# A graph network on one core: the first layer's product put ahead of its sum over neighbours

## The chip, the cores and the metric

The kernel runs on one core of a Trainium2 chip. The metric is device time of one launch in microseconds (us). The kernel before takes 2505.34 us (median of three runs, 2504.49 to 2506.42). The engines are named as the profile names them: PE (TensorE), DVE (VectorE), ACT (ScalarE), POOL (GpSimd) and SP (SyncE, which issues most DMAs here).

## The reference

There are 3125 nodes with 256 features, and 50,000 weighted edges sorted by destination. Four layers follow one another; each is added to its input and normalized by row. What the change touches is the first:

```
support  = x @ W0                                  # 3125x256 by 256x256
messages = edge_weight[:, None] * support[dst]     # 50,000 x 256
x = layernorm(x + segment_sum(messages, src, 3125) + b0)
```

With A[dst, src] the matrix of summed edge weights, the sum is `A.T @ (x @ W0)`, which is also `(A.T @ x) @ W0`. The second and third layer (`L1`, `L2`) also sum weighted neighbours with the same matrix, followed by products, in the third with batch norms. The fourth (three rounds) takes a maximum over neighbours. All is float32.

## The kernel before

Nodes are padded to 25 tiles of 128 (`NT`), put together in five groups of five tiles (`NG`, `GT`), 640 nodes (`GC`) each. The dense matrix A (3200 x 3200, float32) lies in DRAM. It is zeroed first; then the edges are scattered into it in 392 steps of 128 edges (POOL, `scatter`, L599: one indirect DMA per step). Where several edges share a cell, PE and DVE have added their weights beforehand (`turn_keys`, L1659; `sum_step`, L1674; `compare`, L877; `set_place`), two steps at a time, in 196 rounds: this edge stage runs ahead of the scatter. Behind the scatter POOL runs `leave_edges` (L658, 392 more indirect DMAs), which prepares the fourth layer.

The edges are sorted, so the rows of A fill from the top. The scatter is cut into 14 blocks of 28 steps (`BLOCKS`). `block_done` (POOL) reports a block four steps into the next one; the last is reported as soon as it has landed. SP reads from `need_i` how many blocks each of the six entries of `GROUPS0` (tiles 0-4, 5-9, 10-14, 15-19, 20-22, 23-24 of A's rows) waits for, and then loads that group's tiles of A, 128 x 640 (320 KB each), column group by column group, into the five slots of `a_ring` (L478).

Layer 0 (125 tiles of A): ACT rounds each tile to PE's one-pass float format into `hi_ring` (L1461) and the tile of x beside it (L1462); DVE subtracts to get the rest into `lo_ring` (`split0`, L983); PE makes the three products high x high, high x low, low x high with x as the weights and A moving, in 12 matmuls of 320 columns per tile (`aggregate0`, L1749 to L1753). So the sums come out turned, features by nodes. DVE adds each group's sums to `AT` (`add_group`, L975). Only then come the products with W0 (`dense0`, L1762, two float32 matmuls per node tile), and DVE adds x and b0, takes mean and variance, and scales (`take_layer`, `sum_layer`, `reciprocals`, `norm_layer`); the last two column groups of that are done inside the start of layer 1. Before all that DVE has made the low part of x (`low_part`, L1014, L1015).

Layers 1 and 2 use the same scheme of parts (`high_parts`, `split`, `aggregate`, L1724 to L1728), all loads of A anew (L486). Layer 1's first column group starts once the normalized x of all nodes is coming. After layer 2, DVE's `take_list` waits for what `leave_edges` left, and everything behind it (`list_ends`, the fourth layer) starts from there.

Of the kernel before, what the change touches and what calls it, by code (L numbers as in the profile page):

```python
# [26 lines left out]
PIECE = GC // 2  # L27
WIDE = 2
VIEW = WIDE + 2
BLOCKS, RUN = 14, 14  # L30
# [44 lines left out]
def build(nc, src_steps, dst_steps, w_steps, src_flat, dst_flat, w_flat, x, W0, b0, W1L, b1L, eps, W1, b1, g1, be1,  # L75
# [11 lines left out]
    with ExitStack() as ctx:  # L87
# [23 lines left out]

        acc = HT

        X_LO = [one_pass(f"x_lo{n}", buf, [P, NT, D]) for n, buf in enumerate(("xT", "XA", "XB"))]
# [3 lines left out]
        g_ring, s_ring = rings[:, 0:RING, :], rings[:, RING:2 * RING, :]  # L118

# [181 lines left out]
        scattered = [sem(f"scattered{b}") for b in range(BLOCKS)]  # L301
# [3 lines left out]
        blocks_done, need_ready, y0_out = sem("blocks_done"), sem("need_ready"), sem("y0_out")  # L305
        reach_ready, flag_ready = sem("reach_ready"), sem("flag_ready")
        a_in = [sem(f"a_in{j}") for j in range(GT)]
        a_used = sem("a_used")
# [40 lines left out]
        Z = {"L0": 0, "L1": 1, "prep": 2}  # L349
# [13 lines left out]
        def bank0(g, c, k):  # L363

            other = (NG * g + c) % 2 if g < len(GROUPS0) - 1 else 0
            return bank[4 * other + k]
# [53 lines left out]
        def _(sp):  # L420
# [137 lines left out]
        def _(pool):  # L558
# [36 lines left out]
            def scatter(t):  # L595

                if t % GROUP == 0:
                    pool.wait_ge(placed, t // GROUP + 1)
                pool.indirect_dma_start(out=A, out_offset=bass.IndirectOffsetOnAxis(ap=place_i[:, t:t + 1], axis=0),  # L599
                                        in_=total[:, t:t + 1], in_offset=None).then_inc(scattered[t // CB], 16)  # L600

            def scatter_serially():
# [5 lines left out]
                def step(t, b, i):  # L608
# [23 lines left out]
                    while n:  # L632
# [13 lines left out]
                                            in_=one[:, 1:2], in_offset=None, compute_op=ALU.add).then_inc(scattered[b], 16)  # L646
                    hold(pool, "pool", scattered[b], 16 * i + 16)
# [101 lines left out]
            def block_done(b):  # L749
                pool.wait_ge(scattered[b], 16 * CB)  # L750
                pool.sem_inc(blocks_done, 1)
# [23 lines left out]
        def _(v):  # L775
# [190 lines left out]
            def add_group(g, c):  # L966

                v.wait_ge(a_used, GT + tile0(g, c, GROUPS0[g][-1]) + 1)
                for f in range(FH):
                    for o in range(2):  # L970
                        at = c * GC + o * PIECE
                        y, sofar = bank0(g, c, 2 * f + o)[:, 0:PIECE], AT[:, f, at:at + PIECE]
                        if g:
                            v.wait_ge(y0_out, 4 * (NG * (g - 1) + c) + 2 * f + o + 1)
                            v.tensor_tensor(sofar, y, sofar, ALU.add).then_inc(y0_out, 1)  # L975
                        else:
                            v.tensor_copy(sofar, y).then_inc(y0_out, 1)

            def split0(g, c, ks):
                for k in ks:  # L980
                    n = tile0(g, c, k)
                    v.wait_ge(hi_ready, n + 1)
                    v.tensor_tensor(lo_ring[:, n % GT, :], a_ring[:, n % GT, :], hi_ring[:, n % GT, :].bitcast(F32), ALU.subtract  # L983
                                    ).then_inc(split_ready, 1)
# [15 lines left out]
            def split(layer, c, k, js=range(GT)):  # L1000

                for j in js:
                    hold(v, "dve", hi_ready, (layer * NT + NG * c + k) * GT + j + 1)
# [3 lines left out]
            def low_part(ch, c, layer):  # L1007
# [4 lines left out]
                else:  # L1012
                    x_rows = (XA, XB)[layer][:, bass.ds(c * GT, GT), :]
# [13 lines left out]
            def reciprocals(ch, n):  # L1027

                for j in range(GT):
                    last = v.bn_aggr(mv[:, j, :], stats[:, j, :])  # L1030
                last.then_inc(var_ready, 1)
                hold(v, "dve", sd_ready, n + 1)
                ch.link(v.reciprocal(rstd[:, :], sd[:, :]))

# [28 lines left out]
            def take_layer(c, layer, y=tmp):  # L1063
                dst = lambda j: y[:, j, :]
                if layer == 0:
                    take(c, "L0", tile(XA, c), dst)
                else:
                    take(c, "L1", lambda j: rows["b1L"][0][:, :], dst)

            def sum_layer(ch, c, layer, y=tmp):  # L1070
                flat_y = y[:, :, :].rearrange("p t d -> p (t d)")
                if layer == 0:
                    ch.link(v.tensor_tensor(y[:, :, :], y[:, :, :], row_group("b0"), ALU.add))
                else:
                    ch.link(v.scalar_tensor_tensor(out=flat_y, in0=flat_y, scalar=0.0, in1=tiles(XB, c).rearrange("p t d -> p (t d)"),
                                                   op0=ALU.max, op1=ALU.add))
                statistics(ch, lambda j: y[:, j, :])

            def norm_layer(c, layer, y=tmp):
                if layer == 0:  # L1080
                    scale_rows(lambda j: y[:, j, :], tile(XB, c)).then_inc(x_ready, 1)
# [8 lines left out]
            for c in range(NG):  # L1090
                low_part(straight(), c, 0)
            before_this = None
            for g in range(len(GROUPS0)):
                for c in range(NG):

                    ahead = 2 if c else 0
                    split0(g, c, GROUPS0[g][:ahead])
                    if before_this is not None:
                        add_group(*before_this)
                    split0(g, c, GROUPS0[g][ahead:])  # L1100
                    before_this = (g, c)
# [905 lines left out]
```

## Time and profile before

| | |
|---|---|
| median of three runs | 2505.34 us |
| profiled execution, its own time | 2512.55 us |
| its span, first to last instruction | 2511.0 us |
| PE, PEld (weight load) busy | 2043.8, 1542.7 us |
| DVE, ACT, POOL busy | 1641.4, 687.8, 1468.3 us |

Busy times are taken from one execution. A matmul's end is modelled, so neighbouring matmuls overlap in the record: what a matmul costs in a stream is read from the distance of starts. A wait in brackets is the time for which the engine had been idle, and what ended it.

### The profile page before, as it was taken

The page shows a single profiled execution, that of the slowest core. Times are in us where ns is not written, and L with a number is a line of the kernel's source. Part 1 is how long each engine was busy: PE and PEld are TensorE (multiplying, and loading weights), DVE is VectorE, ACT ScalarE, POOL GpSimd, SP SyncE. Part 2 cuts the span into 40 slices and gives each one's busy share as a digit, 9 for nine tenths or more (in the row PEclk, how much of TensorE's full clock was granted, in tenths as well). Part 3 has the DMA queues.
Part 4 walks back from the last instruction along what each step waited for, and adds up shares of the span by engine and source line. Part 5 has one row for each costly group of instructions (what it writes and reads, how often), then busy time and mean ns, then how long its engine had stood idle before and what let it go on. Part 6 is the DMA issues. An engine that isn't in the chain of part 4 may idle for free. (4 is left out here: it accounts for less than half of the span.)

```text
span 2511.0 us, 35717 instructions
## 1 busy us (share of the span) xinstructions
PE 2043.8 (81%) x12221; PEld 1542.7 (61%) x12221; DVE 1641.4 (65%) x3099; ACT 687.8 (27%) x1395; POOL 1468.3 (58%) x1439
## 2 busy tenths in 40 slices
PE   2979799174689999799987798778998888999994
PEld 1867699174588998788875554336654464544353
DVE  8999855143674445633345369995489974589776
ACT  0000055043145453445544332221210012010015
POOL 2777777777777777773037745774567323467111
PEclk9595599587899999899988899999999998999997
DMA  8770066043245554455540346985567533467302
GB/s 330 279 225 2 15 175 168 11 132 105 53 122 142 138 151 114 124 136 154 144 126 22 111 172 227 328 313 184 189 235 268 182 104 125 165 229 253 126 26 68
DMA packets 168079, 387.58 MB, mean 154 GB/s; under 512 B 50269, under 2 KB 74951, under 8 KB 164716
## 3 DMA queue, kind: packets, MB, share of 16 engines
q1 hardware_dynamic: 114764, 320.30, 39.1%
q0 software_dynamic: 53152, 65.14, 9.5%
q8 instruction: 97, 1.59, 0.3%
q14 instruction: 66, 0.54, 0.1%
HBM read 256.02 MB, written 129.29 MB: 153 GB/s over the span
## 5 line engine op out<-in xcount | busy, mean ns | idle before, releaser
L1876 PE MATMUL bank<-o_ring,h_parts 128*128 128x392 bf16 x3600 | 668.8, 333 | 75.2 <-DVE XA L1221 44.1
L1876 PEld LDWEIGHTS bank<-o_ring,h_parts 128*128 128x128 bf16 x3600 | 330.8, 99 | 389.1 <-issue 99.7
L683 POOL DMA_INDIRECT rings<-pool_in,list_src x408 | 402.9, 987 | 284.5 <-DVE rings L1233 166.4
L1221 DVE TENSOR_TENSOR XA<-bank,XA 128x784 f32<-128x784 f32 x480 | 461.3, 968 | 119.3 <-PE bank L1876 118.7
L658 POOL DMA_INDIRECT places_and_list<-il_val,il_idx x392 | 438.3, 1118 | 135.3 <-issue 130.0
L599 POOL DMA_INDIRECT adjacency<-total,place_i x392 | 400.6, 1022 | 146.5 <-issue 118.2
L1004 DVE TENSOR_TENSOR lo_ring<-a_ring,hi_ring 128x640 fp32r<-128x640 f32 x250 | 204.2, 826 | 261.8 <-ACT x_hi_ring L1435 256.7
L1724 PE MATMUL bank<-hi_ring,x_hi_ring 128*128 128x320 f32 x1000 | 235.3, 317 | 27.8 <-DVE lo_ring L1004 23.4
L1429 ACT ACTIVATE hi_ring<-a_ring 128x640 fp32r<-128x640 f32 x250 | 184.3, 737 | 219.8 <-DMA a_ring<-adjacency 199.7
L1726 PE MATMUL bank<-lo_ring,x_hi_ring 128*128 128x320 f32 x1000 | 232.2, 314 | 0.0
L1728 PE MATMUL bank<-hi_ring,x_lo 128*128 128x320 f32 x1000 | 231.7, 314 | 0.0
L1461 ACT ACTIVATE hi_ring<-a_ring 128x640 fp32r<-128x640 f32 x125 | 92.0, 736 | 505.3 <-DMA a_ring<-adjacency 505.2
L877 DVE TENSOR_SCALAR same_key<-bank,keyE 128x384 bf16<-128x384 f32 x392 | 215.6, 609 | 8.4 <-PE bank L1659 7.9
L1749 PE MATMUL bank<-hi_ring,x_hi_ring 128*128 128x320 f32 x500 | 119.5, 321 | 123.6 <-DVE lo_ring L983 121.8
L1233 DVE SCALAR_TENSOR_TENSOR rings<-rings,seg 128x256 f32<-128x256 f32 x408 | 194.6, 477 | 27.2 <-DMA rings<-pool_in,list_src 8.8
L983 DVE TENSOR_TENSOR lo_ring<-a_ring,hi_ring 128x640 fp32r<-128x640 f32 x125 | 101.3, 824 | 165.9 <-ACT x_hi_ring L1462 164.1
L1659 PE MATMUL bank<-ident,keyE 128*128 128x128 f32 x784 | 188.4, 386 | 11.2 <-DVE w_before L868 6.4
L1724 PEld LDWEIGHTS bank<-hi_ring,x_hi_ring 128*128 128x128 f32 x1000 | 170.7, 193 | 33.0 <-DVE x_lo L1015 18.6
L1556 ACT ACTIVATE h_parts<-h_rest 128x256 bf16<-128x256 f32 x75 | 30.8, 416 | 536.9 <-DVE h_rest L1253 536.9
L704 POOL DMA_INDIRECT a_ring<-running_max,end_row x75 | 71.7, 955 | 173.8 <-PE bank L1944 159.3
L1726 PEld LDWEIGHTS bank<-lo_ring,x_hi_ring 128*128 128x128 f32 x1000 | 171.4, 192 | 0.0
L1728 PEld LDWEIGHTS bank<-hi_ring,x_lo 128*128 128x128 f32 x1000 | 171.2, 192 | 0.0
(281 smaller groups left out, 2974.7 us busy)
## 6 DMA issues: line engine op xcount, KB each, us to landing
a_ring<-adjacency SPq DMA_DIRECT2D x375, 320.0 KB
running_max<-rings SPq DMA_DIRECT2D x102, 512.0 KB, 3.4
adjacency<-AT SPq DMA_DIRECT2D x25, 1600.0 KB, 6.4
o_ring<-picks SPq DMA_DIRECT2D x50, 784.0 KB, 5.7
o_ring<-places SPq DMA_DIRECT2D x25, 784.0 KB, 5.9
picks<-o_ring SPq DMA_DIRECT2D x25, 784.0 KB, 5.1
rings<-pool_in,list_src POOLq DMA_INDIRECT x408, 4.2
pool_in<-AT SPq DMA_DIRECT2D x10, 640.0 KB, 3.3
```

Source lines behind the costliest of these rows:

```text
L599: pool.indirect_dma_start(out=A, out_offset=bass.IndirectOffsetOnAxis(ap=place_i[:, t:t + 1], axis=0), in_=total[:, t:t + 1], in_offset=No ...
L658: pool.indirect_dma_start(out=IL, out_offset=bass.IndirectOffsetOnAxis(ap=il_idx[:, t:t + 1], axis=0), in_=il_val[:, t:t + 1], in_offset=N ...
L683: pool.indirect_dma_start(out=g_ring[:, u, :], out_offset=None, in_=H[l], in_offset=bass.IndirectOffsetOnAxis(ap=list_src[:, t:t + 1], axis=0)
L877: v.tensor_scalar(same_key[:, t % EQS, :], key_rows[i % 2][:, u * P:(u + 3) * P], key[:, t:t + 1], None, ALU.is_equal).then_inc(eq_ready, 1)
L1004: v.tensor_tensor(lo_ring[:, j, :], a_ring[:, j, :], hi_ring[:, j, :].bitcast(F32), ALU.subtract).then_inc(split_ready, 1)
L1221: v.tensor_tensor(run, got, run, ALU.max).then_inc(chunk_free, 1)
L1233: v.scalar_tensor_tensor(out=s_ring[:, u, :], in0=s_ring[:, (u - 1) % RING, :], scalar=seg[:, r:r + 1], in1=g_ring[:, u, :], op0=ALU.min, ...
L1659: last = pe.transpose(key_rows[i % 2][:, u * P:(u + 1) * P], keyE[:, c].to_broadcast([P, P]), ident[:, :])
L1724: pe.matmul(bank[2 * f + o][:, 0:PIECE], x_hi, a_hi[o], start=first, stop=False)
L1726: pe.matmul(bank[2 * f + o][:, 0:PIECE], x_hi, a_lo[o], start=False, stop=False)
L1728: last = pe.matmul(bank[2 * f + o][:, 0:PIECE], x_lo, a_hi[o], start=False, stop=final)
L1876: last = pe.matmul(out[o], h_parts[:, m % H_SLOTS, part, f * P:(f + 1) * P], o_ring[:, m % O_SLOTS, cols[o]], start=l < 2 and part == 0 an ...
```

## The change

Layer 0 is computed in the other order: `x @ W0` first, A times that second.

- In the edge stage, from round 118 on, every third round gets two transposes of a tile of x (`turn_x0`) and two rounds later its product with W0 (`multiply_x0`, two float32 matmuls). ACT takes both out of PSUM, the second into `XW` (in the room of `xT`).
- A tile of A is loaded as before, but used as it is: `aggregate0` takes 128 x 128 pieces of it, float32, as PE's weights and 256 columns of `XW` as the moving operand. Five float32 matmuls per tile of A. Sums come out by node, 1280 columns for a column group, in three PSUM banks, two sets alternating (`strip0`). b0 is added by a matmul with a row of ones in group 3 (25 float32 matmuls in all).
- The rounding on ACT, `split0` and `low_part` of layer 0 on DVE, and `dense0` are gone. `add_group` is one DVE instruction per column group and group of tiles, which adds x in the first.
- A second ring of five slots (`a_ring_b`, in the room of `rings`) makes ten tiles of A on chip; SP waits for a slot's previous use only from the eleventh tile on.
- Mean, variance and scaling of layer 0 run in the last group's loop, for all five column groups, before layer 1 starts; layer 1's start has none of them left inside.
- The scatter is cut into 28 blocks of 14 steps, with four semaphores in turn.

```diff
-BLOCKS, RUN = 14, 14
+BLOCKS, RUN = 28, 7
+S_TURNS = 4
+        XW, sums0 = by_node(xT), by_node(AT)
...
+        BIASED = 3
+        FIRST_X = 118
+        X_TURNS = {FIRST_X + 3 * t: t for t in range(NT)}
+        X_PRODUCTS = {FIRST_X + 3 * t + 2: t for t in range(NT)}
...
-                        sp.wait_ge(a_used, n + 1)
-                        sp.dma_start(a_ring[:, n % GT, :], A_rows[k * P:(k + 1) * P, c * GC:(c + 1) * GC]).then_inc(a_in[n % GT], 16)
+                        if n >= SLOTS0:
+                            sp.wait_ge(a_used, GT + n - SLOTS0 + 1)
+                        sp.dma_start(slot0(n), A_rows[k * P:(k + 1) * P, c * GC:(c + 1) * GC]).then_inc(a_in0[n % SLOTS0], 16)
...
             def add_group(g, c):
                 v.wait_ge(a_used, GT + tile0(g, c, GROUPS0[g][-1]) + 1)
...
+                sofar = tiles(sums0, c).rearrange("p t d -> p (t d)")
+                if g:
+                    v.wait_ge(y0_out, NG * (g - 1) + c + 1)
+                    v.tensor_tensor(sofar, strip0(g, c), sofar, ALU.add).then_inc(y0_out, 1)
+                else:
+                    v.tensor_tensor(sofar, strip0(g, c), tiles(XA, c).rearrange("p t d -> p (t d)"), ALU.add).then_inc(y0_out, 1)
...
             for g in range(len(GROUPS0)):
                 for c in range(NG):
...
+                    add_group(g, c)
+                    if g == len(GROUPS0) - 1:
+                        if c:
+                            inverses(straight(), ln("L0", c - 1))
+                            norm_layer(c - 1, 0)
+                        v.wait_ge(y0_out, NG * g + c + 1)
+                        statistics(straight(), tile(sums0, c))
+                        variances()
...
+            def turn_x0(t):
...
+                for f in range(FH):
+                    last = pe.transpose(bank[6][:, f * P:(f + 1) * P], XA[:, t, f * P:(f + 1) * P], ident[:, :])
+                last.then_inc(x_made, 1)
+            def multiply_x0(t):
...
+                pe.wait_ge(x_kept, 2 * t + 1)
+                for f in range(FH):
+                    last = pe.matmul(bank[7][:, 0:D], x_turned[:, t % 2, f, :], W0s[:, f, :], start=f == 0, stop=f == FH - 1)
+                last.then_inc(x_made, 1)
...
             def aggregate0(g, c):
+                if NG * g + c >= 2:
+                    pe.wait_ge(y0_out, NG * g + c - 1)
                 ks = GROUPS0[g]
+                for j in range(GT):
+                    out = strip0(g, c)[:, j * D:(j + 1) * D]
+                    if g == BIASED:
+                        pe.matmul(out, row0[:, :], rows["b0"][0][:, :], start=True, stop=False)
+                    for k in ks:
+                        n = tile0(g, c, k)
+                        if j == 0:
...
+                            pe.wait_ge(a_in0[n % SLOTS0], 16 * (n // SLOTS0 + 1))
+                        last = pe.matmul(out, slot0(n)[:, j * P:(j + 1) * P], XW[:, k, :],
+                                         start=k == ks[0] and g != BIASED, stop=k == ks[-1])
+                        if j == GT - 1:
+                            last.then_inc(a_used, 1)
...
             pe.wait_ge(x_ready, 1)
             turn(tile_of(XB, 0), 0, TP["L1"])
+            pe.wait_ge(y0_out, NG * len(GROUPS0))
             aggregate(0, 1)
```

## Rows read from the trace of the kernel before

**Rows 1.** Instructions by line, whole span: count | busy us, mean ns | idle before.
```profile
L599 POOL DMA_INDIRECT adjacency<-total,place_i x392 | 400.6, 1022 | 146.5 <-issue 118.2 <-DVE place_i L887 23.7 <-DMA adjacency<-total,place_i 4.2
L1749 PE MATMUL bank<-hi_ring,x_hi_ring 128*128 128x320 f32 x500 | 119.5, 321 | 123.6 <-DVE lo_ring L983 121.8 <-DVE AT L975 1.8
L983 DVE TENSOR_TENSOR lo_ring<-a_ring,hi_ring 128x640 fp32r<-128x640 f32 x125 | 101.3, 824 | 165.9 <-ACT x_hi_ring L1462 164.1
```

**Rows 2.** Stretches: busy us of PE, PEld, DVE, ACT, POOL; PE clock, DMA share, GB/s.
```profile
150.00:175.00 25.00, 19.29 (x216) 16.00 (x214) 24.59 (x59) 0.00 (x0) 17.15 (x18) 0.86 0.88 245
250.00:275.00 25.00, 23.56 (x200) 21.00 (x200) 23.66 (x55) 0.00 (x0) 18.90 (x21) 0.50 0.02 1
325.00:350.00 25.00, 25.00 (x173) 25.00 (x172) 14.41 (x23) 14.30 (x28) 19.67 (x18) 1.00 0.72 187
450.00:475.00 25.00, 0.00 (x0) 0.00 (x0) 0.86 (x3) 0.00 (x0) 18.90 (x21) 0.53 0.02 0
```

**Rows 3.** Timeline behind the scatter: start us, us, engine, line, operation [idle before].
```profile
582.37 0.96 POOL L599 DMA_INDIRECT adjacency<-total,place_i  x1 [0.30 <-issue]
...
587.93 48.55 SPq L478 DMA_DIRECT2D a_ring<-adjacency  x24
592.18 0.74 ACT L1461 ACTIVATE hi_ring<-a_ring 128x640 fp32r<-128x640 f32 x1 [35.79 <-DMA a_ring<-adjacency]
...
594.22 0.87 PE L1749 MATMUL bank<-hi_ring,x_hi_ring 128*128 128x320 f32 x2 [34.90 <-DVE lo_ring L983]
...
698.35 0.53 PE L1724 MATMUL bank<-hi_ring,x_hi_ring 128*128 128x320 f32 x2 [0.95 <-issue]
```

**Rows 4.** Timeline of POOL and DVE, three places: scatter steps beside DVE.
```profile
297.73 1.49 DVE L1015 TENSOR_TENSOR x_lo<-XA,x_lo 128x1280 fp32r<-128x1280 f32 x1
298.12 1.96 POOL L599 DMA_INDIRECT adjacency<-total,place_i  x1 [0.30 <-issue]
...
559.36 1.68 DVE L975 TENSOR_TENSOR AT<-bank,AT 128x320 f32<-128x320 f32 x4 [2.12 <-PE bank L1753]
560.90 0.96 POOL L599 DMA_INDIRECT adjacency<-total,place_i  x1 [0.30 <-issue]
```

**Rows 5.** Timeline of PE: float32 matmuls in a stream; one-pass ones after idling.
```profile
986.73 1.03 PE L1762 MATMUL bank<-W1Ls,AT 128*128 128x256 f32 x4
987.60 1.03 PE L1762 MATMUL bank<-W1Ls,xT 128*128 128x256 f32 x4
...
594.89 0.74 PE L1751 MATMUL bank<-lo_ring,x_hi_ring 128*128 128x320 f32 x2
595.42 0.74 PE L1753 MATMUL bank<-hi_ring,x_lo 128*128 128x320 f32 x2
```

**Rows 6.** Timeline of DVE, end of the edge stage.
```profile
287.72 2.26 DVE L877 TENSOR_SCALAR same_key<-bank,keyE 128x384 bf16<-128x384 f32 x4 [0.24 <-PE bank L1659]
...
292.20 0.17 DVE L887 TENSOR_TENSOR place_i<-moved,keyE 128x8 int32<-128x8 f32 x1
```

**Rows 7.** DVE: a group by line, and its timeline at the end of layer 0.
```profile
L1221 DVE TENSOR_TENSOR XA<-bank,XA 128x784 f32<-128x784 f32 x480 | 461.3, 968 | 119.3 <-PE bank L1876 118.7
...
675.84 1.73 DVE L1024 BATCH_NORM_STATS2 stats<-tmp 128x6 f32<-128x256 f32 x5
678.62 0.19 DVE L1033 RECIPROCAL rstd<-sd 128x5 f32<-128x5 f32 x1 [0.57 <-ACT sd L1408]
678.85 1.70 DVE L1042 TENSOR_SCALAR XB<-tmp,mv,rstd 128x256 f32<-128x256 f32 x5
695.90 0.83 DVE L1014 CAST x_lo<-XB 128x1280 fp32r<-128x1280 f32 x1
696.76 1.49 DVE L1015 TENSOR_TENSOR x_lo<-XB,x_lo 128x1280 fp32r<-128x1280 f32 x1
```

**Rows 8.** Timeline: PE in layer 1's first column group; POOL at the list.
```profile
722.46 0.87 PE L1724 MATMUL bank<-hi_ring,x_hi_ring 128*128 128x320 f32 x2 [6.28 <-DVE lo_ring L1004]
...
1287.92 0.55 POOL L669 DMA_DIRECT2D places<-idx_b  x1 [126.81 <-DVE idx_b L930]
```

More of the change, by code:

```diff
@@ L1002, in split @@
                 for j in js:
-                    hold(v, "dve", hi_ready, (layer * NT + NG * c + k) * GT + j + 1)
+                    hold(v, "dve", hi_ready, ((layer - 1) * NT + NG * c + k) * GT + j + 1)
                     v.tensor_tensor(lo_ring[:, j, :], a_ring[:, j, :], hi_ring[:, j, :].bitcast(F32), ALU.subtract).then_inc(split_ready, 1)
@@ L1012, in low_part @@
                 else:
-                    x_rows = (XA, XB)[layer][:, bass.ds(c * GT, GT), :]
+                    x_rows = XB[:, bass.ds(c * GT, GT), :]
                 ch.link(v.tensor_copy(lo, x_rows))
@@ L1063, in take_layer @@
             def take_layer(c, layer, y=tmp):
[L1064 to L1068, printed above, removed]
+                take(c, "L1", lambda j: rows["b1L"][0][:, :], lambda j: y[:, j, :])
             def sum_layer(ch, c, layer, y=tmp):
                 flat_y = y[:, :, :].rearrange("p t d -> p (t d)")
[L1072 to L1076, printed above, removed]
+                ch.link(v.scalar_tensor_tensor(out=flat_y, in0=flat_y, scalar=0.0, in1=tiles(XB, c).rearrange("p t d -> p (t d)"),
+                                               op0=ALU.max, op1=ALU.add))
                 statistics(ch, lambda j: y[:, j, :])
@@ L1080, in norm_layer @@
                 if layer == 0:
[L1081 removed]
+                    scale_rows(tile(sums0, c), tile(XB, c)).then_inc(x_ready, 1)
                 else:
@@ L1089, in _ @@
             v.wait_ge(il_zeroed, 16 * 5)
-            for c in range(NG):
-                low_part(straight(), c, 0)
-            before_this = None
             for g in range(len(GROUPS0)):
                 for c in range(NG):
[L1096 to L1101, printed above, removed]
-                    if g == len(GROUPS0) - 1 and c >= 2:
-                        take_layer(c - 2, 0)
-                        sum_layer(straight(), c - 2, 0)
-                        reciprocals(straight(), ln("L0", c - 2))
-                        norm_layer(c - 2, 0)
-            for layer in range(1, 3):
-                split(layer, 0, 0, EARLY)
-                if layer:
-                    done = layer - 1
-                    if done:
-                        evacuate(NG - 1, done)
-                    else:
-                        add_group(len(GROUPS0) - 1, NG - 1)
+                    add_group(g, c)
[5 more added lines that the diff above has]
+                        statistics(straight(), tile(sums0, c))
+                        variances()
+            for layer in range(1, 3):
+                done = layer - 1
+                if done:
+                    split(layer, 0, 0, EARLY)
+                    evacuate(NG - 1, done)
                     take_layer(NG - 2, done)
                     take_layer(NG - 1, done, tmp_b)
+                else:
+                    inverses(straight(), ln("L0", NG - 1))
+                    norm_layer(NG - 1, 0)
+                    split(layer, 0, 0, EARLY)
                 low_part(straight(), 0, layer)
@@ L1122, in _ @@
                 split(layer, 0, 1)
-                if layer:
+                if done:
                     sum_layer(straight(), NG - 2, done)
@@ L1128, in _ @@
                 split(layer, 0, 2)
-                if layer:
+                if done:
                     sum_layer(straight(), NG - 1, done, tmp_b)
@@ L1426, in high_parts @@
                 for j in js:
-                    hold(act, "act", a_in[j], 16 * (layer * NT + NG * c + k + 1))
+                    hold(act, "act", a_in[j], 16 * (LOADS0 + (layer - 1) * NT + NG * c + k + 1))
                     act.activation(hi_ring[:, j, :], a_ring[:, j, :], ACT.Copy)
@@ L1766, in nodes @@
                 return B[:, f, bass.ds(c * GC + j * P, P)]
-            def dense0(c):
-                pe.wait_ge(y0_out, 4 * (NG * (len(GROUPS0) - 1) + c + 1))
-                for j in range(GT):
-                    product(c, "L0", [(nodes(AT, c, j, f), W0s[:, f, :]) for f in range(FH)], j)
             def dense1(c):
```

121 lines of the change are left out of this document (54 added, 67 removed).

## The prediction

> **What bounds the kernel now.** First the groups by line, then the stretches, then the timeline where PE waits longest. The scatter is 392 steps on POOL, 400.6 us busy [rows 1]; PE's first matmul of layer 0 idles 123.6 us, behind DVE's rests [rows 1]. The stretches say what for: between 325 and 350 us PE works without a gap (173 one-pass matmuls in 25 us, 0.145 us each, granted clock 1.00), and between 450 and 475 us it does nothing, while POOL goes on scattering [rows 2]. So PE is ahead of the scatter and waits for blocks of A. The last step starts at 582.37 us, SP issues the next loads at 587.93, the first tile is there at 592.18, PE starts at 594.22, and layer 1's sums at 698.35 [rows 3]. With 14 blocks, tiles 20 to 22 end at 94% of the edges (2944 of 3125 nodes), which is 13.2 blocks, so they wait for the 14th as tiles 23 and 24 do: 25 of 125 tiles, all of W0's products for them and the normalizing stand in the 104 us from 594 to 698. That stretch is what the change can shorten. Ahead of it lie PE's idle time and the scatter; behind it everything follows in order.
>
> **The scatter.** A step lasts 0.96 us with 0.30 between steps where DVE reads PSUM (560.90, beside L975 at 559.36), and 1.96 us beside DVE's L1015 from SBUF to SBUF (298.12) [rows 4]. 392 steps of 0.96 are 376 us; 24 of the 400.6 [rows 1] are held up by DVE's rests and low parts (L983, L1014, L1015), which all go. What DVE does instead beside the scatter is 25 additions with one operand in PSUM, like L975. So the last step starts at 582.4 - 24 = 558 us. The Trainium skill (SBUF — State Buffer, "SBUF: two separate sides") has it that DVE takes the ports it shares with GpSimd in a two-port mode or with two SBUF inputs, and that the other then waits; by it the additions out of PSUM hold nothing, and the whole 24 us are won; had they held the ports as well, 25 x 0.5 = 12 us of them would stay. The row of L975 agrees.
>
> Smaller blocks: tiles 20 to 22 now need 27 of 28 blocks, reported four steps into the last, 9 steps before its end: 558 - 9 x 1.26 = 547 us. From issue to the first tile 4.25 us (587.93 to 592.18 [rows 3]), so PE may begin group 4 at 551. Fourteen more reports and reads of a register on POOL have no row; I take them at nothing, since a report waits for steps issued 5 us earlier; at 0.3 us each (the gap between steps) they would be 4 us.
>
> **The edge stage gets longer.** It ends at 292.2 us; near its end DVE waits for PE's keys 0.24 us in every four comparisons (two rounds) [rows 6], and PE's clock is 0.50 (0.86 at 150 us) [rows 2]: the two are evenly matched. Each of 25 node tiles adds two transposes and two float32 matmuls. In a stream, four float32 instructions of 256 columns (two matmuls, each recorded as two) take 0.87 us at full clock (986.73 to 987.60 [rows 5]), 0.435 us a matmul, so a node tile is 0.87 plus about 0.25, or double that at the lower level (1.2 for 2.4 GHz). Less the slack of three rounds, 0.36 us, that is 19 us in all at the upper level and 47 at the lower; none if PE's waits swallow it. I take 30, as both levels occur here: end at 322 us. The scatter does not feel it, being paced by POOL. ACT's 50 copies lie beside; ACT is idle there [rows 2].
>
> **PE in layer 0.** One tile of A: 5 x 0.435 = 2.18 us instead of 12 x 0.145 = 1.74. This is PE's loss, and it must come out of its idle time. Bounds: a one-pass matmul of 256 columns would be 0.116 us (0.145 x 256/320 [rows 2]), which would only save 3 us of the tail, as group 4 isn't there before 551; the lower clock gives 0.87. I take 0.435: the rows of L1762 have the same weights (128 x 128 float32, new ones for each matmul) and the same 256 columns. The skill (FP8 and Floating Point Precision, "TensorE Precision Notes") counts four passes for true float32: 5 x 4 x 256 columns against 12 x 320, a third more, which speaks against the change. It would give 2.13 us a tile at 2.4 GHz, 6 us less over all tiles than my row.
>
> Groups 0 to 3: 500 matmuls and 25 for b0, 228 us, plus 2 for the start at the lower clock, as at 594 us (two one-pass matmuls in 0.53 us, 594.89 to 595.42 [rows 5], for 0.29 at full clock). 322 + 230 = 552 us, as good as the 551 at which group 4 is there. Group 4: 75 x 0.435 = 33, to 585. Group 5 is loaded by then (scatter's end 558 + 5.6 + 4.3 = 568); its first column group, 10 matmuls, ends at 589. Loads: 320 KB per 2.18 us are 150 GB/s; 187 were moved between 325 and 350 us [rows 2].
>
> **DVE's tail.** PE needs 4.35 us per column group here, DVE more. Its addition has 1280 elements: 968 ns for 784 out of PSUM [rows 7] scales to 1.58, the same size in SBUF took 1.49; 1.5. Statistics and aggregation: 675.84 to 678.62 less 0.57 of waiting, 2.2; reciprocal to scaling 0.23; scaling 1.75 [rows 7]. First column group 3.7, four more 5.7 each: 26.5 us, then the last root, reciprocal and scaling, 2.5: 29. Before PE can start layer 1 DVE still splits two tiles (2 x 0.82 [rows 1]) and makes a low part, 695.90 to 698.25 [rows 7]: 33 us behind 589, 622. PE has been waiting by then and starts at the lower clock: 2 us. Turning x on PE and ACT lies beside DVE.
>
> **Layer 1's first column group** loses the two normalizations inside it: the wait of 6.28 us [rows 8] and the slow start behind it, 8 us together.
>
> **The list.** POOL waits 126.81 us for DVE before it stores the places [rows 8]; with DVE 82 us earlier and POOL 24 us earlier, 69 remain. So all behind moves along.
>
> **Sum.** Layer 1 at 624 for 698.35: 74 us; 8 more: 82. The profiled execution took 2512.55 us (span 2511.0 and 1.5 around it), 7.2 above the median of the runs; 2430.5 there is 2423 by the median.
>
> **Rivals.** (A) PE is late: the edge stage grows by 50 us rather than 30, or PE drops to its lower level between groups. Each us above 30 is a us of the end; 50 gives 2443. For it: clock 0.50 late in that stage [rows 2]; against it: 0.86 earlier in the same stage.
>
> (B) The scatter isn't freed, or small blocks and the heavier loading cost it what it wins. Then group 4 starts at 582.4 - 11 + 4 = 575, 23 us later: 2446. Against it the rows of L975.
>
> (C) Slower: float32 matmuls in the stage run at the lower level throughout, since their stream is broken by waits for tiles. 525 x 0.87 = 457 from 322 gives 779, groups 4 and 5 to 853, layer 1 at 886: 188 - 8 = 180 us more than before, 2685. It decides from 0.57 us a matmul on: layer 1 then starts at 706, which the 8 us make up. Against it: clock 1.00 in the stretch from 325 us, under waits for tiles of the same kind.
>
> (D) It does more than I count: if the edge stage swallows the x products and DVE's tail runs at PE's 4.35 us per group, 5 to 8 us of the tail go and layer 1's start gains a little more: 2411.
>
> (E) It does nothing for the end, because the list or another wait takes over; the 69 us left on POOL speak against it.
>
> **Chances.** Forecast 0.63, A 0.16, B 0.09, C 0.04, D 0.07, E 0.01. Range 2405 to 2448: from D to behind B. Less than 0.2% (5 us) either way is what a measurement here can't tell from no change. Faster 0.94, same 0.01, slower 0.05.
>
> **What would show it.** Layer 1's first matmul (L1724 before) near 624 us; the scatter's last step near 558, its steps 0.96 us beside DVE; the edge stage's end near 322; float32 starts 0.217 us apart per instruction; PE idle little before group 4, then in the tail; DVE's five rounds 5.7 us apart; no wait of 6 us in layer 1's first column group; POOL's wait before the places near 69 us. Wrong it is if PE is still in group 3 when the scatter ends, or if the tail takes over 45 us.

## The result, and the profile after

| | before | after |
|---|---|---|
| median (four runs each, side by side) | 2505.88 us | 2420.27 us |
| lowest, highest | 2504.49, 2512.66 | 2417.92, 2422.20 |
| ratio, 95% interval | | 0.9655 [0.9638, 0.9673] |
| profiled execution, its span | 2512.55, 2511.0 | 2422.2, 2420.7 |
| PE, DVE, POOL busy | 2043.8, 1641.4, 1468.3 | 2080.6, 1509.3, 1460.1 |

The medians differ by 85.6 us; 82 were forecast. The profiled executions differ by 90.3: that of before was 7 us above its median, that of after 2 us. Of the 90.3 us, 5.5 lie behind the storing of the places, in the list ends and the fourth layer, which the change doesn't touch.

First the groups by line of the kernel after (count, busy us and mean ns, idle before), which answer to [rows 1]; the adjacency's scatter is now L626, the sums of layer 0 L1781:

```profile
L626 POOL DMA_INDIRECT adjacency<-total,place_i x392 | 375.7, 958 | 147.2 <-issue 117.4 <-DVE place_i L914 24.1 <-DMA adjacency<-total,place_i 5.4
L1781 PE MATMUL bank<-xT,a_ring 128*128 128x256 f32 x650 | 149.5, 386 | 5.2 <-DMA a_ring<-adjacency 4.2 <-DVE eps L952 0.9
L1781 PE MATMUL bank<-xT,a_ring_b 128*128 128x256 f32 x600 | 137.5, 383 | 7.5 <-DMA a_ring_b<-adjacency 7.5
L999 DVE TENSOR_TENSOR AT<-bank,AT 128x1280 f32<-128x1280 f32 x25 | 37.2, 1487 | 195.0 <-PE bank L1781 195.0
```

The scatter's busy time is 24.9 us shorter, and PE's idle time in front of layer 0's sums fell from 123.6 us to 13. DVE now waits for PE there (195 us), not PE for DVE.

The same three stretches as in [rows 2] (PE, PEld, DVE, ACT, POOL busy; PE clock, DMA share, GB/s):

```profile
250.00:275.00 25.00, 20.88 (x221) 17.57 (x222) 21.44 (x52) 4.60 (x12) 18.90 (x21) 1.00 0.03 2
...
325.00:350.00 25.00, 25.00 (x118) 22.06 (x117) 3.68 (x3) 0.00 (x0) 18.95 (x20) 1.00 0.45 147
...
450.00:475.00 25.00, 18.41 (x86) 15.89 (x84) 2.98 (x2) 0.00 (x0) 18.93 (x20) 0.96 0.12 29
```

Where PE did nothing from 450 to 475 us it now works for 18.4 of 25 us; in the edge stage (first row) the granted clock is 1.00 where it was 0.50.

Then the timeline of the kernel after (start us, us, engine, line, operation, idle before), the answer to [rows 3] and the end of [rows 6]:

```profile
303.65 0.17 DVE L914 TENSOR_TENSOR place_i<-moved,keyE 128x8 int32<-128x8 f32 x1
304.17 12.72 PE L1781 MATMUL bank<-xT,a_ring 128*128 128x256 f32 x50 [0.91 <-DVE eps L952]
...
475.89 4.51 PE L1781 MATMUL bank<-xT,a_ring_b 128*128 128x256 f32 x10 [7.48 <-DMA a_ring_b<-adjacency]
...
542.95 2.23 SPq L505 DMA_DIRECT2D a_ring<-adjacency  x5
546.42 1.48 PE L1781 MATMUL bank<-xT,a_ring 128*128 128x256 f32 x4 [3.87 <-DMA a_ring<-adjacency]
558.38 0.95 POOL L626 DMA_INDIRECT adjacency<-total,place_i  x1 [0.30 <-issue]
585.82 1.49 DVE L999 TENSOR_TENSOR AT<-bank,AT 128x1280 f32<-128x1280 f32 x1 [2.83 <-PE bank L1781]
...
620.23 0.87 PE L1756 MATMUL bank<-hi_ring,x_hi_ring 128*128 128x320 f32 x2 [2.81 <-DVE x_lo L1032]
```

When the last scatter step starts, PE has been in group 4 for 12 us; before, it had 25 tiles still ahead of it. Layer 1 starts at 620.23 for 698.35: 78.1 us. The rest is behind it. PE's 6.28 us of waiting in layer 1's first column group [rows 8] has become 0.77, and the last row of [rows 8] stands at 1203.10 for 1287.92, 84.8 us earlier, with a wait of 52.46 us left on POOL. From there to the end of the span it is 1223.1 us before and 1217.6 after; over all profiles of this study that stretch takes 1211 to 1223 us, so a difference of a few us there says nothing.

```profile
641.60 0.53 PE L1756 MATMUL bank<-hi_ring,x_hi_ring 128*128 128x320 f32 x2 [0.77 <-DVE lo_ring L1021]
...
1203.10 0.54 POOL L696 DMA_DIRECT2D places<-idx_b  x1 [52.46 <-DVE idx_b L957]
```

Last DVE's tail, from the same timeline: two additions of the last group, and what lies between them.

```profile
595.74 1.46 DVE L999 TENSOR_TENSOR AT<-bank,AT 128x1280 f32<-128x1280 f32 x1
...
599.29 1.73 DVE L1041 BATCH_NORM_STATS2 stats<-AT 128x6 f32<-128x256 f32 x5
601.42 1.46 DVE L999 TENSOR_TENSOR AT<-bank,AT 128x1280 f32<-128x1280 f32 x1
602.80 0.18 DVE L1051 RECIPROCAL rstd<-sd 128x5 f32<-128x5 f32 x1
603.01 1.81 DVE L1064 TENSOR_SCALAR XB<-AT,mv,rstd 128x256 f32<-128x256 f32 x5
```

No line has a bracket: DVE doesn't wait in this round, and a round is 601.42 - 595.74 = 5.68 us. The tail is bound by DVE, as PE needs 4.3 us for the same column group.

### The profile page after: what moved, and what is told of

The parts are those of the page before. It is cut to its first block and busy times, and to the rows that moved or that the text cites. A ratio compares the mean times of both kernels' runs of the same rounds, so it can differ in the third digit from the quotient of the medians.

```text
span 2420.7 us, 35018 instructions
## 1 busy us (share of the span) xinstructions
PE 2080.6 (86%) x12071; PEld 1551.1 (64%) x12071; DVE 1509.3 (62%) x2844; ACT 579.2 (24%) x1195; POOL 1460.1 (60%) x1439
## 5 line engine op out<-in xcount | busy, mean ns | idle before, releaser
L685 POOL DMA_INDIRECT places_and_list<-il_val,il_idx x392 | 453.8, 1158 | 134.9 <-issue 128.6
L626 POOL DMA_INDIRECT adjacency<-total,place_i x392 | 375.7, 958 | 147.2 <-issue 117.4
L1021 DVE TENSOR_TENSOR lo_ring<-a_ring,hi_ring 128x640 fp32r<-128x640 f32 x250 | 204.1, 825 | 268.7 <-ACT x_hi_ring L1445 264.5
L1756 PE MATMUL bank<-hi_ring,x_hi_ring 128*128 128x320 f32 x1000 | 236.2, 318 | 20.6 <-DVE lo_ring L1021 14.2
L1439 ACT ACTIVATE hi_ring<-a_ring 128x640 fp32r<-128x640 f32 x250 | 184.4, 737 | 226.8 <-DMA a_ring<-adjacency 199.9
L904 DVE TENSOR_SCALAR same_key<-bank,keyE 128x384 bf16<-128x384 f32 x392 | 216.2, 611 | 18.7 <-PE bank L1670 18.6
L1670 PE MATMUL bank<-ident,keyE 128*128 128x128 f32 x784 | 169.8, 357 | 11.4 <-DVE w_before L895 6.5
L699 POOL DMA_INDIRECT list_ends<-list_pos,end_idx x136 | 133.5, 982 | 47.3 <-issue 43.8
L999 DVE TENSOR_TENSOR AT<-bank,AT 128x1280 f32<-128x1280 f32 x25 | 37.2, 1487 | 195.0 <-PE bank L1781 195.0
L1781 PE MATMUL bank<-xT,a_ring 128*128 128x256 f32 x650 | 149.5, 386 | 5.2 <-DMA a_ring<-adjacency 4.2
```

Of the source, the lines that this page charges most:

```text
L685: pool.indirect_dma_start(out=IL, out_offset=bass.IndirectOffsetOnAxis(ap=il_idx[:, t:t + 1], axis=0), in_=il_val[:, t:t + 1], in_offset=N ...
L904: v.tensor_scalar(same_key[:, t % EQS, :], key_rows[i % 2][:, u * P:(u + 3) * P], key[:, t:t + 1], None, ALU.is_equal).then_inc(eq_ready, 1)
L1021: v.tensor_tensor(lo_ring[:, j, :], a_ring[:, j, :], hi_ring[:, j, :].bitcast(F32), ALU.subtract).then_inc(split_ready, 1)
L1439: act.activation(hi_ring[:, j, :], a_ring[:, j, :], ACT.Copy)
L1756: pe.matmul(bank[2 * f + o][:, 0:PIECE], x_hi, a_hi[o], start=first, stop=False)
```

## The experiments

Each time stands beside runs of the kernel before on the same chip: 2507.39 us (13 runs) for e1 to e4, 2507.05 (9) for e5, b1, f1 and f2, 2507.11 (3) for g1 and g2, 2503.84 (9) for f3 and h2. The theory: the gain is what PE no longer does behind the scatter; it needs blocks of 14 steps (a group of tiles starts earlier), a scatter that DVE doesn't hold, ten slots for A, and the products of x out of the way. The main rivals: PE late (A), and a scatter not freed (B).

**The blocks: e1 (kernel after with the old blocks) and b1 (kernel before with the new ones).**

```diff
 e1, against after:
-BLOCKS, RUN = 28, 7
+BLOCKS, RUN = 14, 14
 b1, against before:
-BLOCKS, RUN = 14, 14
+BLOCKS, RUN = 28, 7
+S_TURNS = 4
```

> The changed kernel with the scatter in 14 blocks of 28 steps again. Theory (PE is ahead of the scatter, so when a group's rows are reported sets its start): tiles 20 to 22 wait for the last block, group 4 starts near 568 us instead of 546.4, layer 1 near 642 instead of 620.2, about 2442 us in all, 22 more. Rival (the new order alone carries the gain, and the blocks only move waits about): within 4 us of 2420.

> The kernel before with the scatter in 28 blocks of 14 steps, and nothing else of the change. Theory: group 4 is reported near 570 us rather than 586, its 15 tiles (27 us) are done when group 5 comes, layer 1 starts some 18 us earlier: 2487 us. Rival (the tail of normalizing sets layer 1's start, whatever the blocks): 2505.

e1 took 2445.19 us (2441.89 to 2448.19), ratio 0.975 [0.9728, 0.9772]: 25 us back (theory 22). b1 took 2486.06 (2484.53 to 2489.27), ratio 0.9913 [0.9893, 0.9933]: 21 us won without the rest (theory 18). PE's timeline in e1:

```profile
492.96 4.72 PE L1781 MATMUL bank<-xT,a_ring_b 128*128 128x256 f32 x10 [24.46 <-DMA a_ring_b<-adjacency]
...
567.57 9.50 PE L1781 MATMUL bank<-xT,a_ring 128*128 128x256 f32 x34 [7.73 <-DMA a_ring<-adjacency]
...
641.06 0.87 PE L1756 MATMUL bank<-hi_ring,x_hi_ring 128*128 128x320 f32 x2 [2.81 <-DVE x_lo L1032]
```

and in b1:

```profile
573.59 0.87 PE L1750 MATMUL bank<-hi_ring,x_hi_ring 128*128 128x320 f32 x2 [29.29 <-DVE lo_ring L984]
...
682.30 0.53 PE L1725 MATMUL bank<-hi_ring,x_hi_ring 128*128 128x320 f32 x2 [0.95 <-issue]
```

Group 4 starts 21 us later in e1 than in the kernel after and 20.6 us earlier in b1 than in the kernel before; layer 1 follows by 20.8 and 16.1, the storing of the places by 21.1 and 16.2; the few us more in the times lie behind it. The scatter's last step is at 558.05 us in e1 (558.38 after) and at 584.67 in b1 (582.37 before [rows 3]), so 14 more reports cost 0.3 to 2.3 us. About a quarter of the gain is the cut of the scatter alone. e1 also splits the rest: in it, as before the change, the last 25 tiles wait for the last block, and PE starts on them at 567.57 us for 594.22 [rows 3], 26.7 us earlier, nearly all of which is the scatter's earlier end (558.05 for 582.37). From there to layer 1 it is 73.5 us for 104.1, 30.6 us less. So of the 78.1 us by which layer 1 starts earlier, 26.7 come with the faster scatter, 30.6 from the shorter work behind it, and 20.8 from the smaller blocks.

**DVE beside the scatter: e2 and e3.** The kernel after with 115 additional subtractions of 128 x 640, of the size of the old `split0`, one for each tile of groups 0 to 4; in e2 both operands lie in SBUF, in e3 one lies in PSUM. What they write is not read.

```diff
+                    if g < len(GROUPS0) - 1:
+                        for i, _ in enumerate(GROUPS0[g]):
 e2:
+                            last = v.tensor_tensor(flat_XB(4 + 3 * i), flat_XB(0), flat_XB(1), ALU.subtract)
 e3:
+                            last = v.tensor_tensor(flat_XB(4 + 3 * i), flat_XB(0), bank[6][:, 0:P].unsqueeze(1).to_broadcast([P, GT, P]), ALU.subtract)
```

> The changed kernel with 115 subtractions of 128x640 float32 on DVE, both operands and the result in SBUF, beside the scatter (five per column group, groups 0 to 4); nothing reads them. Theory (the old subtractions held the scatter's steps): steps beside them last 1.0 to 1.6 us instead of 0.96, the scatter's last step moves from 558 to about 575 us, group 4 and all behind it by 17: about 2437 us. Rival (the scatter got faster for another reason, the loads or ACT's work): last step stays near 558, 2420 us.

> As the run before, with the second operand of the 115 subtractions in PSUM. Theory (only DVE work between SBUF and SBUF holds the scatter): steps stay at 0.96 us, last step near 558, 2420 us. Rival (any DVE work beside the scatter holds it): the same 17 us as with both operands in SBUF, 2437 us.

e2: 2431.41 us (2426.47 to 2434.94), ratio 0.9701 [0.9677, 0.9724], 11 more than the kernel after. e3: 2418.69 (2417.61 to 2425.58), ratio 0.9644 [0.9624, 0.9663], the same as after. The timeline of POOL and DVE, first in e2:

```profile
424.71 3.76 DVE L1115 TENSOR_TENSOR XB<-XB 128x640 f32<-128x640 f32 x5
425.65 1.44 POOL L626 DMA_INDIRECT adjacency<-total,place_i  x1 [0.30 <-issue]
427.39 1.17 POOL L626 DMA_INDIRECT adjacency<-total,place_i  x1 [0.30 <-issue]
428.87 0.96 POOL L626 DMA_INDIRECT adjacency<-total,place_i  x1 [0.30 <-issue]
...
572.21 1.17 POOL L626 DMA_INDIRECT adjacency<-total,place_i  x1 [0.31 <-issue]
```

and in e3:

```profile
424.87 3.74 DVE L1115 TENSOR_TENSOR XB<-XB,bank 128x640 f32<-128x640 f32 x5
425.08 0.96 POOL L626 DMA_INDIRECT adjacency<-total,place_i  x1 [0.30 <-issue]
426.35 0.96 POOL L626 DMA_INDIRECT adjacency<-total,place_i  x1 [0.30 <-issue]
427.61 0.96 POOL L626 DMA_INDIRECT adjacency<-total,place_i  x1 [0.30 <-issue]
```

The same DVE time, 3.75 us for five; only the place of one operand differs. Two steps of e2 are held for 0.48 and 0.21 us, no step of e3 is. The last step of e2 stands at 572.21 us, 13.8 later than in the kernel after, and its layer 1 starts 13.8 later too (634.06); the places are stored 10.9 later (1213.95), about what the medians show. So a held scatter moves all that is behind it. The 13.8 us are less than the 24.9 of before, since here five subtractions in a row hold two steps (0.69 us per five). In the kernel before they mostly stood one by one, and its trace has the rest:

```profile
420.31 1.44 POOL L599 DMA_INDIRECT adjacency<-total,place_i  x1 [0.30 <-issue]
422.05 1.55 POOL L599 DMA_INDIRECT adjacency<-total,place_i  x1 [0.31 <-issue]
423.90 0.96 POOL L599 DMA_INDIRECT adjacency<-total,place_i  x1 [0.30 <-issue]
```

The first two have a subtraction of L983 beside them (from 420.09 and 421.94 us), the third only L975. Over the whole scatter 55 steps beside L983 or the low parts (L1014, L1015) last longer than 0.98 us, by 24.7 us in all. Of the 280 steps without these lines beside them one does. Of these, 23 have ACT's rounding (L1461, L1462) beside them, and none of the 23 is held. In the kernel after it is one step of 392. The Trainium skill (SBUF — State Buffer, "SBUF: two separate sides") has it that an instruction of DVE with two SBUF inputs and one of GpSimd that reads SBUF shut each other out of a shared pair of ports; both traces agree on which instructions hold a step, and e3 shows that an operand in PSUM is enough to be rid of it. Rival B falls: the scatter is freed, and e1 has shown that the small blocks don't cost what that wins.

**The slots: e4**, the kernel after with one ring of five slots in use.

```diff
-SLOTS0 = 2 * GT
+SLOTS0 = GT
```

> The changed kernel with five slots for tiles of A instead of ten. Theory (a column group of sums keeps all its tiles until the last fifth of its matmuls, so with five slots the next tiles are only loaded then): five loads behind each other, 4.5 us to the first and 1.7 for each further one, come to some 18.7 us per column group of five tiles instead of 10.8, PE ends groups 0 to 3 near 690 us, layer 1 starts near 790, about 2590 us: slower than before the change. Rival (loads of 4.5 us hide behind 10.8 us of matmuls in any case): 2420 to 2430 us.

2499.45 us (2490.13 to 2505.92, 10 runs), ratio 0.9974 [0.9959, 0.9989]. Nearly the whole gain is gone, but the expectation was too high by 90 us. PE's timeline in e4 at two column groups:

```profile
365.64 1.47 PE L1781 MATMUL bank<-xT,a_ring 128*128 128x256 f32 x4 [1.37 <-DMA a_ring<-adjacency]
367.55 0.70 PE L1781 MATMUL bank<-xT,a_ring 128*128 128x256 f32 x2 [0.45 <-DMA a_ring<-adjacency]
368.67 10.14 PE L1781 MATMUL bank<-xT,a_ring 128*128 128x256 f32 x44 [0.42 <-DMA a_ring<-adjacency]
...
380.34 1.49 PE L1781 MATMUL bank<-xT,a_ring 128*128 128x256 f32 x4 [1.54 <-DVE AT L1001]
```

From one column group to the next 14.7 us (365.64 to 380.34), where 18.7 was expected and ten slots give 10.8. The five tiles of a column group are all used up to its last five matmuls, so a slot is free only there, and a tile takes about 4 us from issue to use (4.25 in [rows 3], 3.5 in the kernel after): an estimate of 10.8 + 4 = 15. The expectation had put the five loads behind each other; here PE's three waits come to 2.2 us (1.37, 0.45 and 0.42), so the loads lie beside each other. Layer 1 starts at 697.98 us, as before the change. With one ring the new order of the products, together with the freed scatter and the smaller blocks, gains next to nothing.

**The products of x: e5 and g2** (the same kernel twice), with the x work behind the edge stage.

```diff
-                if i in X_TURNS:
-                    turn_x0(X_TURNS[i])
-                if i in X_PRODUCTS:
-                    multiply_x0(X_PRODUCTS[i])
             sum_step(CH - 1)
+            for t in range(NT):
+                turn_x0(t)
+                multiply_x0(t)
```

> The changed kernel with the 25 tiles of x turned and multiplied by W0 one after the other behind the edge stage, not inside it. Theory (inside, they cost 11.5 us of the stage's end, and PE has 11.4 us of waits for blocks left before group 4): the edge stage ends near 292 again, PE starts its sums near 340 instead of 304, of these 36 us 11 are taken up by PE's waits, 25 reach the end: 2445 us. Rival (PE's start doesn't matter, since the scatter sets the end): 2420.

> The kernel with the products of x behind the edge stage once more, for a second profile: the first profiled execution took 2429.6 us, 12 below the median of its runs, with layer 1 starting at 633.9 us (13.7 later than in the changed kernel) and a clock of 0.63 to 1.00 in the edge stage. Theory: the other executions lose the 12 us before layer 1, because the edge stage has its clock at 0.50 to 0.70 all along, ends 8 to 12 us later than 286 us, and PE has no waits left that could take that up: layer 1 at 642 to 648 for a profiled execution near 2441. Rival: layer 1 starts near 634 in those too and the 12 us lie in the layers behind it.

e5: 2441.55 us (2429.58 to 2442.14, 5 runs), ratio 0.9736 [0.9716, 0.9756]; g2: 2441.21 (two runs), ratio 0.9745 [0.9711, 0.9779]. The first profile was of an execution 12 us below the others; g2 profiled one of the usual kind. Ends of the edge stage: 286.12 and 293.68 us; start of the sums and of layer 1:

```profile
336.17 10.96 PE L1780 MATMUL bank<-xT,a_ring 128*128 128x256 f32 x50
...
633.91 0.87 PE L1755 MATMUL bank<-hi_ring,x_hi_ring 128*128 128x320 f32 x2 [2.64 <-DVE x_lo L1032]
```

for e5, and for g2:

```profile
343.68 6.64 PE L1780 MATMUL bank<-xT,a_ring 128*128 128x256 f32 x30
...
641.46 0.87 PE L1755 MATMUL bank<-hi_ring,x_hi_ring 128*128 128x320 f32 x2 [2.64 <-DVE x_lo L1032]
```

From the sums' start to layer 1 it is 297.7 and 297.8 us, with no wait of PE for a block in between; in the kernel after it is 620.23 - 304.17 = 316.1. So by this difference the kernel after has 18.3 us of slack in layer 0, up to a start at 322.5 us, and past that each us by which PE starts later is a us of layer 1's start (from e5 to g2 7.51 and 7.55). This is rival A's mechanism, seen working; in the kernel after its point isn't reached. Of g2's theory the greater part held: its edge stage ran at 0.53 and 0.50 from 200 to 250 us, where e5's had 0.86 and 0.63, but at 0.81 in the next 25 us; it ended 7.6 us later, just under the 8 to 12 expected; and of the 11 us between the two profiled executions 7.5 lie before layer 1 (641.46 us, half a us under what was expected). By the storing of the places (1210.96 and 1223.45 us) 5 more had come in layers 1 and 2, where the theory had none.

**The clock in the edge stage: g1**, with the products of x in every second round, so that they end 28 rounds before the stage does.

```diff
-        X_TURNS = {FIRST_X + 3 * t: t for t in range(NT)}
-        X_PRODUCTS = {FIRST_X + 3 * t + 2: t for t in range(NT)}
+        X_TURNS = {FIRST_X + 2 * t: t for t in range(NT)}
+        X_PRODUCTS = {FIRST_X + 2 * t + 1: t for t in range(NT)}
```

> The changed kernel, with the products of x in every second round of the edge stage from round 118 on instead of every third, so that they end near round 168 of 196 and the stage's last 28 rounds have none. Theory: the x work itself is what holds the granted clock at 1.00 after 200 us (three kernels without it there show 0.50 to 0.86 in the 25-us stretches from 200 to 275 us, six with it 0.94 to 1.00). Then the stretch from 200 to 250 us shows 1.00 and the last stretches before the stage's end, from about 270 us on, fall to 0.50 to 0.86; the stage ends at 300 to 308 us. Rival: something else in the changed kernels holds the clock late in the stage, and the last stretches stay at 1.00 with the stage ending at 295 to 303. The time is 2420 plus or minus 5 by either, since the scatter is paced by POOL and the first four groups have 7 us of waiting in them.

2419.31 us (two runs), ratio 0.9657 [0.9617, 0.9698], the same time, as expected. Its stretches (the last columns are PE clock, DMA share, GB/s):

```profile
225.00:250.00 25.00, 22.62 (x230) 19.55 (x228) 20.43 (x47) 6.62 (x18) 18.90 (x21) 1.00 0.02 2
...
265.00:275.00 10.00, 8.68 (x91) 7.34 (x92) 8.31 (x20) 1.92 (x5) 7.56 (x9) 1.00 0.03 3
275.00:285.00 10.00, 8.51 (x82) 7.31 (x81) 9.69 (x24) 0.00 (x0) 7.62 (x8) 0.69 0.02 0
285.00:295.00 10.00, 7.21 (x87) 5.63 (x85) 9.93 (x24) 0.00 (x0) 7.66 (x8) 0.97 0.03 2
295.00:305.00 10.00, 8.33 (x76) 7.33 (x76) 9.38 (x23) 0.00 (x0) 7.65 (x8) 0.54 0.02 0
```

ACT's column shows the x work: it ends between 265 and 275 us, and with it the steady 1.00; the stage ends at 306 us, in the theory's 300 to 308. One stretch behind it is at 0.97: rounds without x run at either level, those with x, but for their first few us, at the upper one.

**Two steps further: f1 and f2.** In the kernel after, the end of layer 0 is 75 + 50 matmuls of tiles 20 to 24 and DVE's tail. f1 cuts those tiles into 20-21, 22 and 23-24, so that each waits only for the block it needs, and adds b0 in group 0, where PE isn't waited for. f2 also moves the normalizing of the last two column groups into layer 1, between the splits of its tiles.

```diff
-GROUPS0 = [range(0, 5), range(5, 10), range(10, 15), range(15, 20), range(20, 23), range(23, NT)]
+GROUPS0 = [range(0, 5), range(5, 10), range(10, 15), range(15, 20), range(20, 22), range(22, 23), range(23, NT)]
-        BIASED = 3
+        BIASED = 0
 f2, besides:
-                        if c:
+                        if 0 < c < NG - 1:
...
+                    inverses(straight(), ln("L0", NG - 2))
+                    for j in range(GT):
+                        split(layer, 0, 1, [j])
+                        scale_one(NG - 2, j)
```

> The changed kernel with group 4 cut in two (tiles 20 and 21; tile 22) and b0 added in group 0 instead of 3. Theory (from 546 us on PE has 25 tiles of 2.16 us left and is the bound up to the tail): tiles 20 and 21 are reported after 26 blocks, near 528 us, 10 tiles leave the stretch behind 546, group 5 starts when its rows are there (568) instead of 581: 13 us less, 2407. Rival (the tail on DVE or the scatter's end sets it already): 2420.

> The run before, and the normalizing of the last two column groups moved into layer 1's first column group, tile by tile between the splits. Theory (DVE's chain of 34 us ahead of layer 1 loses scaling, statistics and the wait for the root, 7 us, and the pieces of 0.35 us fit into DVE's waits of 0.9 us per tile): 7 us less again, 2400 us. Rival (they stall PE inside layer 1 as the old ones did, 6 us): 2407.

f1: 2406.09 us (2404.56 to 2411.65), ratio 0.9602 [0.9583, 0.962], for 2407 expected. f2: 2397.15 (2396.45 to 2404.70), ratio 0.9567 [0.9547, 0.9587], for 2400: both are faster than the kernel before and the kernel after, f2 by 23 us than the latter. Layer 1's first matmul in f1:

```profile
608.21 0.87 PE L1756 MATMUL bank<-hi_ring,x_hi_ring 128*128 128x320 f32 x2 [2.29 <-DVE x_lo L1032]
```

and in f2:

```profile
598.79 0.87 PE L1782 MATMUL bank<-hi_ring,x_hi_ring 128*128 128x320 f32 x2 [1.24 <-DVE x_lo L1032]
```

12.0 and 21.4 us earlier than in the kernel after, for 14.2 and 23.1 us of time. In f1 PE goes from 303 to 567 us without a wait for a block of A above half a us: the slack that e5 showed is used. But f2's profiled execution took 2404.2 us, as long as f1's, and stored the places only 1.7 us earlier (1184.20 and 1185.86). So f3, the deferral alone in the kernel after, and h2, f2 once more:

> The changed kernel with one thing of f2 alone: the normalizing of layer 0's last two column groups is moved into layer 1, between the splits of its tiles; the groups of tiles stay as they are. Theory: DVE's tail bounds the end of layer 0, and two rounds of it leave the path: layer 1 starts 9 us earlier than in the changed kernel, near 611 us, and the time falls by 5 to 9 us to 2411 to 2415 (some of it is given back as waits of PE in layer 1's first column group, as in the kernel before, where one was 6.28 us). Rival: all of it is given back there, since the statistics and the scaling are then on the path of the splits: layer 1 starts earlier and the places are stored when they were, at 1203 us, with 2420 us.

> The kernel with the smaller groups and the deferred normalizing (f2) once more. Its first profiled execution took 2404 us, 7 above the median of its runs and as long as f1's, though layer 1 started 9.4 us earlier than in f1; the places were stored only 1.7 us earlier. Theory: the median of 2397 is the kernel's, and the profiled execution had lost 7 us in layers 1 and 2 with a lower clock there (0.93 and 0.96 from 1000 to 1180 us, for f1's 0.97 and 1.00): the new median is 2395 to 2400, and an execution near it stores the places at about 1177 us. Rival: the deferral gives back what it wins inside layer 1; the median is 2402 to 2408, as f1's, with the places near 1184.

f3: 2415.48 us (2407.15 to 2420.91, 4 runs), ratio 0.9646 [0.9618, 0.9675]. Layer 1 starts 8.2 us earlier than in the kernel after, and the places are stored at 1197.42, 5.7 us earlier, for 5 us of time: its theory, with 2.5 us given back on the way.

```profile
612.00 0.87 PE L1782 MATMUL bank<-hi_ring,x_hi_ring 128*128 128x320 f32 x2 [1.24 <-DVE x_lo L1032]
```

h2: 2396.64 us (2395.54 to 2404.73, 5 runs), ratio 0.9574 [0.9556, 0.9591]: the median of f2 again, so the rival's 2402 to 2408 is out. But its profiled execution too was one of the long ones (2404.7 us, layer 1 at 601.82, 3.0 later than in f2, places at 1183.38), so no trace shows an execution of 2397 us. Where the 8 us between the two kinds lie, and so the other half of this theory, stays open.

## Why the prediction was right

The likeliest case came, within 3 us of the median (2420.27 for 2423), and by the steps it named. What each step gave:

- **Scatter**: last step at 558.38 us for 558, mean step 958 ns; e2, e3 and the held steps of before show the cause.
- **Smaller blocks**: group 4 at 546.42 us; the prediction had the loads there at 551. The loads went out at 542.95 us, 4 us before the forecast 547, and landed 3.5 us later. The report stands behind the fifth step of the last block, which the trace has at 547.00; group 3's loads (472.23) were ahead of their step (476.30) by as much. Why the report comes about three steps before the trace's time of its step stays open. e1 and b1 give the blocks 21 to 25 us, and their reports cost 0.3 us by e1, 2.3 by b1.
- **Edge stage**: the step that was most off, with a wrong picture behind it: end 303.65 for 322. The bounds were 19 and 47 us of growth, by the clock level; I took 30, between them, and it was 11.5. Against e5 and g2, where the stage has no x work, it is 17.5 and 10 us: below even the bound for the upper level, since the x rounds run at clock 1.00 and the rounds they are compared with mostly did not. That they would raise the level had not been thought of. The slack taken off was a wrong reading besides: the 0.24 us of [rows 6] is DVE waiting for PE, and room on PE is what PE waits for DVE, 1.1 us from 250 to 275 us, or about 0.16 in three rounds instead of 0.36. With it the bounds would have been 24 and 52 us, further off.
- **PE per tile**: a column group of three tiles (15 matmuls) takes 6.48 us, 0.432 us a matmul, for 0.435. The price by the Trainium skill (FP8 and Floating Point Precision, "TensorE Precision Notes"), four passes for true float32, was 2.13 us a tile; 6.48 / 3 = 2.16 lies between it and the 2.18 of the row.
- **Groups 0 to 3**: here the early end of the edge stage went. The prediction had PE and block meet within a us (552, 551); in fact PE came early, waited 7.48 us for group 3 and 3.87 for group 4, and each restart ran for some us at the lower level (granted clock 0.50 from 475.89 to 478 and from 548.2 to 551): five matmuls from 475.89 took 4.35 us (2.16 at full clock), 17 from 546.42 took 9.85 (7.34), 0.30 of it a wait. With 1.8 us lost in the same way at the start at 304.17, these waits and restarts are 18 us, the slack that e5 shows. So an error of 18 us in one step moved the sum by almost nothing: before that point the scatter is the bound. That it was harmless is luck of direction: 18 us the other way would have come through whole.
- **DVE's tail**: 585.82 to 620.23, 34.4 us for 33 + 2; rounds of 5.68 us for 5.7; additions 1.49 us for 1.5. Layer 1 came 3.8 us before the forecast 624: group 4 started 4.6 us early and the rest of the way took 0.8 us more.
- **Layer 1's first column group**: its 300 matmuls take 54.7 us from first start to the next group's, 61.4 before, so 6.7 us (which is also 84.8 - 78.1) for 8.
- **The list**: 52.46 us left on POOL for 69. DVE came 85 us earlier as forecast, but `leave_edges` ended only 9 us earlier, not 24: its 392 steps took 453.8 us instead of 438.3, beside a layer 1 that had moved 78 us forward. The trace shows the same holding as in the scatter: 176 of its steps last over 0.98 us (152 before), 167 of them beside DVE's subtraction for layers 1 and 2, again from SBUF to SBUF (L1021; 124 beside L1004 before). The prediction freed the scatter of such work and didn't count that the next 392 steps would meet more of it. With 52 us in hand it cost nothing.

Of the rivals, A's price and its point were right: a us for a us past an end of the stage at 322 us (e5, g2: 322.5); the stage just didn't come near it. B is refuted by the last step at 558.38 us and by e1; C's lower level came only for a few us behind a wait, not throughout (clock 1.00 from 325 to 350 us); of D's first half a part came, the edge stage growing by 11.5 us instead of 30, and was given back at the next block. Why x rounds lift the clock of the edge stage stays open: g1 shows that they do, not by what.

## What to carry to other kernels

When work has to wait for the last piece of a slow producer, count what still stands behind that piece: here the shorter work behind it was worth 31 us of layer 1's start, the faster producer 27, and cutting the pieces so that less waits for the last one 21, and the last was mostly to be had without the others (b1). An error in a step that ends before another bound is harmless, but only up to the slack: write down how many us each step may be late. Keep an operand of DVE's work in PSUM where POOL issues indirect DMAs beside it, and then ask what the next work of POOL will run beside. Give a tile that is used until the end of its group a second slot.

## What the runs showed of the hardware

More work on PE went with a higher clock in the same stage. In all nine kernels with the x products in the edge stage (ten profiles), the stretch from 225 to 250 us shows 1.00; in the three without (before, b1, and e5 in two executions) 0.50 to 0.70. In the kernel after, the level is 0.50 to 0.53 from 185 to 200 us, ACT takes the first turned tile of x out of PSUM at 200.66, and from 200 on it is 1.00. The upper level is not tied to that work: e5 shows 1.00 from 180 to 200 us without it, but doesn't keep it. From 250 to 275 us PE was busy for 23.56 of 25 us before [rows 2] and for 20.88 after, with a tenth more matmuls in the second.

Float32 matmuls with 128 x 128 weights, new ones for each, keep 0.432 us a matmul over 25 us without a gap, and the weight loads (22.06 us busy) lie beside them. What the same stream would take with weights that stay was not measured.

Work of DVE with both inputs in SBUF held POOL's indirect DMAs in three places of this program: the scatter before, the scatter of e2, and `leave_edges`. One operand in PSUM was enough to end it (e3).
